# A transformer layer on eight cores: the stages around the down projection set to overlap, with one engine rounding its input

**Trace summary.** One profiled execution on the slowest core, in us unless ns is written; L12 is line 12 of the kernel. 1 busy time (PEld: TensorE's weight loads), 2 busy tenths in 40 slices (PEclk: granted clock), 3 DMA queues, 4 the chain that ended last, 5 costly groups with the idle time before them and its releaser, 6 DMA issues.

```text
span 3259.9 us, 43275 instructions; the slowest of 8 cores (3246.0 to 3259.9 us)
## 1 busy us (share of the span) xinstructions
PE 2788.0 (86%) x15814; PEld 1409.7 (43%) x15814; DVE 1816.4 (56%) x2446; ACT 1563.8 (48%) x1541; POOL 95.5 (3%) x166
## 2 busy tenths in 40 slices
PE   0059999678789999359937999999999999999999
PEld 0024444443334444124424555555555555555554
DVE  4756631782421111676555666666666666556565
ACT  4768884465423331000025666666665665444443
POOL 0000000000000000000100000000000000000000
PEclk9999999679899999679968999999999999999999
DMA  9965541155497754045423333333434334544442
GB/s 306 333 216 215 211 153 38 40 194 188 124 253 197 168 116 78 0 168 194 155 103 139 133 136 137 131 141 130 142 130 141 131 137 137 171 164 168 156 172 100
DMA packets 79585, 500.85 MB, mean 154 GB/s; under 512 B 10256, under 2 KB 11536, under 8 KB 25872
## 3 DMA queue, kind: packets, MB, share of 16 engines
q1 hardware_dynamic: 58096, 403.69, 35.2%
q0 software_dynamic: 21280, 94.38, 11.9%
HBM read 506.43 MB, written 25.17 MB: 163 GB/s over the span
## 4 chain that ended last, share of the span: by engine, by line
PE 78%; DMA 10%; DVE 7%; issue 2%; ACT 2%; SPq 1%; DVEq 0%; ACTq 0%; POOLq 0%
PE pm L605 27%; PE pm L638 14%; PE pm L519 12%; PE pm L400 10%; PE pm L564 6%; PE pm L587 5%; DMA arena<-wq_u 4%; DVE arena L908 2%; DMA arena<-wdn_u 2%; DVE arena L911 2%; DMA arena<-x 2%; DMA arena<-wo_u 1%; DVE arena L905 1%; PE pm L369 1%; DVE arena L904 1%
## 5 line engine op out<-in xcount | busy, mean ns | idle before, releaser
L908 DVE TENSOR_TENSOR arena<-arena 128x2048 bf16<-128x2048 bf16 (+5 forms) x858 | 917.4, 1075 | 152.9 <-DMA arena<-x 51.1
L605 PE MATMUL pm<-arena 128*128 128x512 bf16 x4096 | 906.6, 379 | 0.0
L834 ACT ACTIVATE arena<-arena 128x2048 bf16<-128x2048 f32 x192 | 366.7, 1910 | 581.9 <-DVE arena L908 566.4
L605 PEld LDWEIGHTS pm<-arena 128*128 128x128 bf16 x4096 | 395.9, 98 | 454.3 <-issue 2.2
L519 PE MATMUL pm<-arena 128*128 128x512 bf16 x2048 | 446.9, 381 | 18.5 <-DVE arena L908 16.1
L638 PE MATMUL pm<-arena 128*128 128x512 bf16 x2048 | 452.5, 379 | 0.2 <-issue 0.2
L908 DVE TENSOR_TENSOR arena<-arena,pm 128x512 f32<-128x512 f32 (+1 forms) x350 | 221.4, 681 | 313.6 <-PE pm L519 298.0
L837 ACT ACTIVATE arena<-arena 128x2048 bf16<-128x2048 f32 x192 | 366.5, 1909 | 56.2 <-PE pm L605 30.6
L400 PE MATMUL pm<-arena 128*128 128x512 bf16 x1536 | 344.5, 381 | 10.1 <-DVE arena L905 10.1
L519 PEld LDWEIGHTS pm<-arena 128*128 128x128 bf16 x2048 | 200.8, 98 | 263.3 <-issue 25.5
L905 DVE TENSOR_SCALAR arena<-pm 128x128 bf16<-128x128 f32 (+1 forms) x195 | 56.4, 289 | 435.5 <-PE pm L587 429.8
(11 more groups left out here) (105 smaller groups left out, 1565.4 us busy)
## 6 DMA issues: line engine op xcount, KB each, us to landing
arena<-wgu_u SPq DMA_DIRECT2D x128, 1024.0 KB, 4.9
arena<-wq_u SPq DMA_DIRECT2D x88, 1024.0 KB, 10.4
arena<-wdn_u SPq DMA_DIRECT2D x64, 1024.0 KB, 6.2
arena<-wpr_u SPq DMA_DIRECT2D x64, 1024.0 KB, 5.5
arena<-wup_u POOLq DMA_DIRECT2D x64, 512.0 KB, 6.6
arena<-x POOLq DMA_DIRECT2D x16, 1024.0 KB, 13.5
arena<-wo_u POOLq DMA_DIRECT2D x16, 1024.0 KB, 6.6
arena<-wo_u SPq DMA_DIRECT2D x16, 1024.0 KB, 6.9
```

The source lines that it names most:

```text
L605: mm = e.matmul(pm[o % 5][:], kc(wqg[u % 3])[:, k, :], actT[:, k, th * 4:th * 4 + 4, :].rearrange("p t c -> p (t c)"), start=k == 0, stop= ...
L834: e.activation(out=wab[n % 2], in_=stg[n % 2], func=AF.Abs).then_inc(S("tw_abs"), 1)
L908: return e.tensor_tensor(out=out, in0=a, in1=b, op=op)
```

**Old kernel.**

| what | before |
| --- | --- |
| time, median of 3 runs | 3261.38 us (3260.61 to 3262.14) |
| profiled execution: its time; span of its slowest core | 3261.48 us; 3259.9 us |
| busy: TensorE, VectorE, ScalarE | 2788.0, 1816.4, 1563.8 us |
| down matmuls (L564), 1024 of 128x512 | 225.5 us busy |

**Computes.**

```python
# x: (8192, 2048); LN = layer norm; BL = x quantized to 8 bits by row, weights to -1/0/1 by one mean
y   = LN(x)
qkv = BL(rms(y) * w1, Wqkv)             # 6144 wide
ctx = rope, causal attention in blocks of 256 tokens, 16 heads of 128
x1  = y + BL(ctx, Wo)
g,v = split((rms(x1) * w2) @ Wup.T)     # Wup: 8192 x 2048, not quantized
x2  = x + x1 + BL(silu(g) * v, Wdown)   # 4096 -> 2048; row maximum over all 4096
z   = LN(x2)
g,u = split(z @ T(Wgu).T)               # T: ternary by groups of 64; 16384 wide
out = x2 + rms(silu(g) * u) @ T(Wpr).T  # 8192 -> 2048
```

**Patch.**

- The fences behind the up projection go; single semaphores take their place, and the buffers are laid out anew.
- VectorE still rounds all 32 blocks, scaling one block ahead, and after each four clips one weight piece. ScalarE now rounds the down weights. TensorE runs the first of the four rounds of the down projection piece by piece, over all 8 tiles.
- The sums of the first 8 pieces of the down weights move from ScalarE, in the output projection, to VectorE, in the first projection.
- x + x1 is added one tile per step of the up projection, and is stored and loaded on the Pool queue among the up weights; it comes back whole, tile by tile, as the rounded blocks free its space.
- The layer norm is split: tiles 0 to 3 between the last down matmuls, tiles 4 to 7 among the first gate matmuls.

```diff
-        for n in range(12):
+        for n in range(16):
             load_wo(n)
-        for n in range(4):
-            load_dn_mean(n)
-        for n in range(12, 16):
-            load_wo(n)
-        for n in range(4, 8):
-            load_dn_mean(n)
-        e.wait_ge(S("o_mm"), 16)
-        for tc in range(NTC + 1):
-            if tc < NTC:
-                if tc >= 2:
-                    e.wait_ge(S("x2_done"), tc - 1)
-                e.dma_start(out=xrd2[tc % 2], in_=x_in[tc * 128:(tc + 1) * 128, :]).then_inc(
-                    S("xr_ld%d" % (tc % 2)), 16)
-            if tc >= 1:
-                e.wait_ge(S("x2_done"), tc)
-                e.dma_start(out=x2_hbm[(tc - 1) * 128:tc * 128, :], in_=y1_t(tc - 1)).then_inc(S("x2_st"), 16)
-        e.wait_ge(S("x2_st"), 16 * NTC)
+        e.wait_ge(S("x2_stA"), 64)
         for n in range(24):
             if n >= 4:
-                e.wait_ge(S("mean_abs"), 72 + n - 3)
+                e.wait_ge(S("mean_abs"), 64 + n - 3)
             e.dma_start(out=dring[n % 4], in_=wdn_u[8 + n]).then_inc(S("dm_ld%d" % (n % 4)), 16)
-        e.drain().then_inc(S("end_sp"), 1)
-
-        fence_wait(e, 2)
         for n in range(32):
-            if n >= 2:
-                e.wait_ge(S("dn_quant"), n - 1)
+            if n < 2:
+                e.wait_ge(S("up_mm"), 124 + 4 * n)
+            else:
+                e.wait_ge(S("dn_a"), n - 1)
             e.dma_start(out=wfsd[n % 2], in_=wdn_u[n]).then_inc(S("dw_ld%d" % (n % 2)), 16)
...
+        for r in range(24):
+            w, p = r // 3, r % 3
+            if r >= 4:
+                v, q = (r - 4) // 3, (r - 4) % 3
+                if q < 2:
+                    e.wait_ge(S("mean_abs"), 48 + 2 * v + q + 1)
+                else:
+                    e.wait_ge(S("dn_part"), v + 1)
+            e.dma_start(out=mring[r % 4], in_=wo_u[2 * w + p] if p < 2 else wdn_u[w]).then_inc(
+                S("om_ld%d" % (r % 4)), 16)
         e.wait_ge(S("at_s"), 16)
         for tc in range(NTC):
-            e.dma_start(out=y1_t(tc), in_=x_in[tc * 128:(tc + 1) * 128, :]).then_inc(S("y1x_ld%d" % tc), 16)
+            e.dma_start(out=y1_t(tc), in_=x_in[tc * 128:(tc + 1) * 128, :]).then_inc(S("tile_ld%d" % tc), 16)
...
+            if 9 <= n < 25 and n % 2:
+                k = (n - 9) // 2
+                t = (k + 4) % 8
+                e.wait_ge(S("x2_done"), k + 1)
+                e.dma_start(out=x2_hbm[t * 128:(t + 1) * 128, :], in_=y1_t(t)).then_inc(
+                    S("x2_stA" if k < 4 else "x2_stB"), 16)
+                if k + 2 < 8:
+                    load_x(k + 2)
+        e.wait_ge(S("x2_stA"), 64)
+        e.wait_ge(S("x2_stB"), 64)
+        for tc in range(NTC - 1, -1, -1):
+            e.wait_ge(S("svq_v"), 32 - 2 * tc)
+            e.dma_start(out=xo1_t(tc), in_=x2_hbm[tc * 128:(tc + 1) * 128, :]).then_inc(S("tile_ld%d" % tc), 16)
...
+        def dn_block(w, c, tc):
+            for kk in range(4):
+                p = c * 4 + kk
+                mm = e.matmul(pm[tc][:], svT[:, 31 - p, tc, :], wqd[c][:, kk * 512:(kk + 1) * 512],
+                              start=p == 0, stop=p == DN_K - 1)
+            if c == 7:
+                mm.then_inc(S("dn_out"), 1)
+            return mm
+
+        def z_turn(t):
+            e.wait_ge(S("zb"), t + 1)
+            if t % 4:
+                e.wait_ge(S("z_cp"), 2 * t)
+            for h in range(2):
+                dst = pm[zbank(t) + h].bitcast(BF16)
+                for j in range(8):
+                    tr = e.transpose(dst[:, j * 128:(j + 1) * 128],
+                                     zb16[t % 2][:, h * 1024 + j * 128:h * 1024 + (j + 1) * 128], identb)
+                tr.then_inc(S("z_tr"), 1)
+
+        e.wait_ge(S("up_cbc_ev"), 2)
+        for c in range(8):
+            e.wait_ge(S("svq_v"), 4 * c + 4)
+            e.wait_ge(S("dn_quant"), c + 1)
+            for tc in range(NTC):
+                mm = dn_block(0, c, tc)
+            if c < 7:
+                mm.then_inc(S("dn_free"), 1)
+        for w in range(1, 4):
             for g in range(2):
                 for c in range(8):
                     e.wait_ge(S("dn_quant"), 8 * w + c + 1)
                     for ti in range(4):
                         tc = g * 4 + ti
-                        if c == 0 and w:
+                        if c == 0:
                             e.wait_ge(S("xo_add"), 8 * (w - 1) + tc + 1)
-                        for kk in range(4):
-                            k = c * 4 + kk
-                            mm = e.matmul(pm[tc][:], svT[:, k, tc, :], wqd[c][:, kk * 512:(kk + 1) * 512],
-                                          start=k == 0, stop=k == DN_K - 1)
-                        if c == 7:
-                            mm.then_inc(S("dn_out"), 1)
+                        mm = dn_block(w, c, tc)
                     if g == 1 and c < 7:
                         mm.then_inc(S("dn_free"), 1)
-        e.drain().then_inc(S("end_pe"), 1)
-
-        fence_wait(e, 3)
-        for tc in range(NTC):
-            e.wait_ge(S("zb"), tc + 1)
-            for h in range(2):
-                e.wait_ge(S("tr_cp"), ntr - 1)
-                transposes(e, ntr % 2, zb16[:, h * 1024:(h + 1) * 1024], 8).then_inc(S("tr"), 1)
-                ntr += 1
-        e.drain().then_inc(S("end_pe"), 1)
-
-        fence_wait(e, 4)
-
-        def group_sum(n):
-
-            e.wait_ge(S("tw_abs"), n + 1)
-            for k in range(KD):
-                mm = e.matmul(pm[5][:, 0:128], quad, kc(wab[n % 2])[:, k, :], start=k == 0, stop=k == KD - 1)
-            mm.then_inc(S("gs_mm"), 1)
+                    if w == 3 and g == 1:
+                        if c == 2:
+                            e.wait_ge(S("xo_add"), 28)
+                            z_turn(0)
+                        elif c == 3:
+                            group_sum(0)
+                        elif c == 4:
+                            z_turn(1)
+                        elif c == 5:
+                            z_turn(2)
+                        elif c == 6:
+                            group_sum(1)
+                        elif c == 7:
+                            z_turn(3)
...
+        e.wait_ge(S("z_cp"), 8)
+        e.wait_ge(S("tern"), 1)
+        gu_matmuls(0, 0)
+        e.wait_ge(S("xo_add"), 32)
+        z_turn(4)
+        group_sum(2)
+        e.wait_ge(S("tern"), 2)
+        gu_matmuls(1, 0)
+        z_turn(5)
+        e.wait_ge(S("tern"), 3)
+        gu_matmuls(2, 0)
+        z_turn(6)
+        z_turn(7)
+        group_sum(3)
+        e.wait_ge(S("z_cp"), 16)
+        for u in range(3):
+            gu_matmuls(u, 1)
...
+        def dn_round(n):
+            w, c = n // 8, n % 8
+            e.wait_ge(S("dw_ld%d" % (n % 2)), 16 * (n // 2 + 1))
+            A(e.activation(out=wfsd[n % 2], in_=wfsd[n % 2], func=AF.Identity, scale=sw["dn"], bias=cMAG))
+            A.wait()
+            if w == 0:
+                e.wait_ge(S("up_mm"), 128)
+            elif c < 7:
+                e.wait_ge(S("dn_free"), 7 * (w - 1) + c + 1)
+            else:
+                e.wait_ge(S("dn_out"), 8 * w)
+            e.activation(out=wqd[c], in_=wfsd[n % 2], func=AF.Identity, bias=cNMAG).then_inc(S("dn_a"), 1)
+
+        e.wait_ge(S("sw"), 3)
+        for c in range(8):
+            dn_round(c)
+        for n in range(8, 32):
+            dn_round(n)
...
+        def last_sums(tc):
+            s1, ssq, m_, var_, al, nb, s1b, ssqb = l3c[tc]
+            e.wait_ge(S("xo_add"), 24 + tc + 1)
+            xo = xo1_t(tc)[:, 1536:2048]
+            e.wait_ge(S("l3_part"), NTC)
+            e.wait_ge(S("l3_ssq"), 2 * tc)
+            e.activation(out=sqs5[:, 0:512], in_=xo, func=AF.Square, accum_out=ssqb).then_inc(S("l3_ssq"), 1)
+            e.activation(out=sqs5[:, 512:1024], in_=xo, func=AF.Identity, accum_out=s1b).then_inc(S("l3_ssq"), 1)
+
...
-            if n < 4:
-                x2_add(2 * n)
-                x2_add(2 * n + 1)
+            if 2 <= j < 10 and th:
+                x2_add(j - 2)
             if j and th:
                 sv_max(j - 1)
-        mean_sum(2)
+            if j == 25 and th:
+                mean_scale(2, pm[3])
...
-        for j in range(31, -1, -1):
-            sv = sv_t(j)
-            C.wait()
-            C(tt(sv, sv, cbc, ALU.mult))
-            C.wait()
-            C(ts(svq_t(j), sv, MAGIC, MAGIC, ALU.add, ALU.subtract))
+        def sv_scaled(p):
+            sv = sv_t(31 - p)
+            return C(tt(sv, sv, cbc, ALU.mult))
+
+        def svq_out(p, step):
+            C.wait(step)
+            if p:
+                e.wait_ge(S("svq_v"), covered(p) + 1)
+            ts(svq_t(31 - p), sv_t(31 - p), MAGIC, MAGIC, ALU.add, ALU.subtract).then_inc(S("svq_v"), 1)
+
+        def dn_clip(n):
+            c = n % 8
+            e.wait_ge(S("dn_a"), n + 1)
+            ts(wqd[c], wqd[c], 1.0, -1.0, ALU.min, ALU.max).then_inc(S("dn_quant"), 1)
+
+        step = sv_scaled(0)
+        for p in range(32):
```

(253 more changed lines are left out.)

105 lines of the change are left out of this document (35 added, 70 removed).

**Outcome.** Run time went down by 5.1%.

The kernel with the change takes 3095.64 us (median) where the one before, run beside it, takes 3261.76 us: ratio 0.9487, 95% interval 0.9469 to 0.9506, 166 us faster. The profiled execution of after has a span of 3095.6 us on its slowest core, against 3259.9 us. The median of after counts one execution of 3539 us, in which the cores of one die ran at a lower granted clock; all ratios and traces are from executions without that.

The account below looks back on a forecast made before the run. TensorE was taken to set the end almost everywhere, but to stand waiting where the change acts. Savings of 55 + 65 + 22 + 12 - 4 = 150 us gave a forecast of 3112 us, range 3080 to 3155.

Parts of the forecast that it names:

- -4 us: First projection: eight sums of down weights on VectorE cost about 4 us, taken off the gain.
- 22 of the 32 us: Output projection: moving the down-weight sums ahead saves 22 of TensorE's 12.9 + 19.2 us of waits.
- 55 us forecast: Up to down projection: TensorE starts after four blocks; down ends some 267 us after up, against 322, 55 saved.
- 66 were reckoned: Between up and down projection: 32 blocks at about 1.9 us and 8 clips take about 66 us.
- 8 were allowed: Down projection, after round one: perhaps 8 us until the last residual tile is back, loaded only when its space is free.
- 171 were reckoned: Down projection: three last rounds of 55 us, with 6 us of transposes and group sums put among them.
- 65 us forecast: Behind the down projection: half the normalisation runs under the last matmuls, idle time left about 25 us, 65 saved.
- 92 us with 21 us of TensorE work: Behind the down projection before the change: the stretch of 92 us, holding 21 us of TensorE work.
- 6 us of work moved in among the down matmuls: Last three down rounds: 6 us of transposes and group sums put among the matmuls.
- priced at 18 us: Before the gate projection, a later rival: late gate weights cost about 18 us more than exposing TensorE's norm; no chance given.
- 12 of 16 us forecast: Start of the up projection: spreading the residual adds saves 12 of the 16 us that TensorE waits for them.
- starving the up projection by 10 us in each of ten steps: Up projection, slower case: crowded Pool queue costs 100 us, gate waits keep 65; about 3276 us, slower given 0.03.

**Why the prediction was right, and where its reasons were not.**

- The main cause. The kernel gained 166 us, 3261.76 to 3095.64 us, because TensorE stands idle less at the stage boundaries; its work did not change. From the first up matmul to the fifth gate unit it was busy 730.3 of 912.5 us and is now busy 724.8 of 785.2 us. By place, on the slowest core of each kernel (in brackets by the medians of the eight cores): 67.4 us (68.1) between down and gate projection, 51.9 us (51.5) between up and down projection, 38.0 us (32.5) in the output projection, 8.0 us (13.0) in the up projection, and 1.0 us lost (2.1 saved) ahead of them.

- The time, forecast as 3112 us with a range from 3080 to 3155 us, fell inside. The forecast gain of 150 us (which makes 3111) was 16 us short, about what the sums of the down weights gave beyond their 22 us. The other four terms, 55, 65, 12 and -4 us, missed by -3.1, +2.4, -4.0 and +3.0 us on the slowest cores. That these nearly cancel is luck. By the medians of the eight cores the sums gave 10.5 us more than forecast, and the eight sums on VectorE, reckoned at a cost of 4 us, cost nothing.

- The sums. The prediction gave their move out of the output projection 22 of the 32 us that TensorE waited there, and did not say why the other 10 should stay. They did not stay, and the move was worth 38.0 us. With the eight sums put back alone, this stretch went from 118.8 to 158.2 us (156.8 before; over the eight cores it grew by 31 to 39 us, and the whole kernel, by its ratio, by some 27): ScalarE, which takes its instructions in order, waited 47.2 us there for transfers into a single buffer, and the rounding of the output weights and the row norm stood behind it. The waits also cost more than their length. Behind the 19.2 us in which TensorE had no matmul its granted clock was 0.50 in 836 to 838 us, the lower of its two levels (1.2 and 2.4 GHz): 16 transposes took 1.86 us instead of 1.06 and 16 matmuls 5.63 us instead of 3.62. That is 2.8 us; the matmuls behind the other wait lost 1.6 us, and 1.5 us are slower matmuls at the start of the stretch.

- From up to down projection: 55 us forecast, 51.9 measured. The mechanism held. With round one of the down projection held back until the last block was rounded, and nothing else, the stretch grew by 30.7 us. The other 21 us were not run alone: by the traces scaling and rounding took 8 us less, the matmuls of round one, with their weights ready, ended 18 us sooner behind them, and some 5 us went to the work put among the last rounds. Sizes were off and nearly cancelled: scaling, rounding and clips took 60.5 us where 66 were reckoned, the wait for the last residual tiles was 16.6 us where 8 were allowed, and the last three rounds with the work put among them took 172.8 us where 171 were reckoned.

- Those 16.6 us are not all the tiles. TensorE was done with round one at 1364.1 us. VectorE, which takes its work in order too, first stood at a clip until 1368.8 us, for a weight piece that ScalarE had got late, and then waited 10.3 us for tile 0. The adds begin with tile 0, and tile 0 is loaded last, since the last blocks free its space: its load was issued at 1356.3 us and took 23.4 us to land, while the four tiles loaded first had landed by about 1360 us. Whether adds in the order of the loads would have hidden some of the wait was not run. That the transfers took so long I read as memory traffic, though no run took it away: from 1340 to 1382 us the DMA engines moved 13.64 MB, 325 GB/s, and the eight tiles took 18.2 us (median) from issue to landing, while the down weights were loaded beside them. The Trainium skill (DMA: Bandwidth & Descriptors, Where 436 GB/s comes from) puts the limit of one core's share of the memory at about 358 GB/s; the trace's mean of 325 is near that, though single microseconds in it reach 429.

- From down to gate projection: 65 us forecast, 67.4 measured, but for a reason that is only partly right. The prediction said that half of the layer norm would run under the last matmuls. With TensorE's part of the norm put back behind all down matmuls the kernel lost 21.4 us; with the first gate weights put behind the norm as well, 25.7 us. The other 42 us (67.4 less 25.7) are there with TensorE's share of the norm fully exposed: in that kernel the stretch takes 85.5 us against 121.1, with the same 50 us of TensorE work, and the down stretch is 6 us shorter, since the transposes have left it. From the last down matmul to the end of the last transposes it takes 32.0 us, where it took 71.5. The chain per tile fell from 8.7 to 4.2 us: the row sum (2.28 us) is taken ahead, on VectorE and ScalarE during the last down matmuls, two passes of 1.28 us became one of 1.35, and the copy of one tile comes while the next is under way. Besides, two of the eight tiles are scaled before the last down matmul ends. How the 42 us split among these four was not run.

- The 65 us do not follow from the numbers given for them either. 92 us with 21 us of TensorE work hold 71 us of idle time; with 25 us left idle that saves 46 us, or 52 with the 6 us of work moved in among the down matmuls. To the fifth gate unit the idle time fell from 70.7 to 13.4 us, and TensorE's busy time from 50.4 to 40.3 us. That the forecast came so near is luck.

- The gate weights made ready early, which I had priced at 18 us once the result was known, are worth 4.3 us (25.7 less 21.4) by these traces and 2.0 us by the medians of the eight cores, which the scatter of the cores covers. Making them takes VectorE's time in the midst of the norm, which VectorE paces: with them put behind it the last transposes end 32.0 us behind the last down matmul (1540.49 to 1572.52), with them among it 48.6 us (1544.07 to 1592.69). Most of what the early work gains it takes from the norm.

- The residual adds spread over the up projection: 12 of 16 us forecast, 8.0 measured on the slowest cores, 13.0 by the medians of the eight, so the forecast held. The waits for the adds went (16.1 us; 13.6 to 19.7 over the cores), but the waits for up weights rose from 2.3 to 10.3 us (from 1.5 to 3.3, to 5.2 to 10.3 over the cores). The weights now share the Pool queue with 1 MB stores and loads; that this delays them was not run alone. Busy DMA engines alone do not tell the two kernels apart: 223 GB/s and 13.6 us for an up piece to land in 850 to 1000 us after, 234 GB/s and 11.8 us in 870 to 1020 us before. The way to a slower time that the prediction named, this queue starving the up projection by 10 us in each of ten steps, showed itself in two waits and not ten.

- The eight sums on VectorE in the first projection, forecast at 4 us, cost 1.0 between the two traces and nothing by the medians (2.1 us saved). On another chip the kernels with them took 698.4 to 699.2 us up to the first output matmul (medians of the eight cores), the one without 697.5: 1 or 2 us at most, and within the scatter of the cores.

**What to carry to other kernels.**

When a stage is said to be hidden, put it back in the open and time it: here 42 of 67 us stayed when TensorE's share was no longer hidden, beside a chain per tile cut from 8.7 to 4.2 us. An engine that takes a side job in order and through one buffer delays all that follows by the transfers, and not only by the job's own work (eight sums of 1.9 us, with 47.2 us of waiting for their transfers, made the output projection 39 us longer). And a wait that is opened up moves to the next resource: freeing the residual's space block by block traded a fence for 16.6 us of waiting while the DMA engines moved 325 GB/s, so the loads that a faster start triggers belong in the sum, and so does the order in which their results are used. Look at all cores before a few microseconds are given to a cause: the slowest core alone put the output projection 5.5 us too high and the up projection 5 us too low.

**What the runs showed that I had not expected.**

A wait of TensorE cost some microseconds more than its length: behind the 19.2 us one its granted clock was 0.50, the lower of its two levels, and the next 16 matmuls of the projection took 5.63 us instead of 3.62. Making the first gate weights early gained 2 to 4 us, no more than the cores scatter, since VectorE, which finishes them, is the engine that the norm waits for.
